# Two directional scans in one run: row subtraction on GpSimd, joins and inputs on TensorE in 64x64 tiles, one long linear scan per tile

## The edit

Both passes become one run of 128 steps. GpSimd does the row subtraction in place of VectorE, with the product now in SBUF. The join of the linear and the clamping scan, before on GpSimd, becomes one more product in TensorE's channel mix (weights and negated weights); the input of a tile is also finished by TensorE, with a negated identity. All of these matmuls are cut into four 64x64 tiles of 256 columns, one for each pair of row and partition half, and lines are laid out so that the four have different quadrants. The two linear scans of a tile become one of 512 elements, for which the first gate of the second row is set to 0. VectorE runs the horizontal scans one step ahead (two in the second half). The addition of the partial mix is always TensorE's, the final sum of GpSimd comes in two halves, each after a row, and three partial mixes stay in SBUF. Loads of x and stores of the partial mix are split into more DMAs.

```diff
     def load(self, sp, g):
-        self.pg.wait(sp, self.x_in[g % self.NX], 16 * (g // self.NX))
-        sp.dma_start(self.x_group(g), self.source[:, g * XG * F:(g + 1) * XG * F]).then_inc(self.x_in[g % self.NX], 16)
+        self.pg.wait(sp, self.x_in[g % self.NX], 64 * (g // self.NX))
+        dst = self.x_group(g).rearrange("p (n h w) -> p n h w", n=XG, h=2)
+        src = self.source[:, g * XG * F:(g + 1) * XG * F].rearrange("(h p) (n r w) -> h r p n w", h=2, n=XG, r=RF)
+        for r, half in itertools.product(range(RF), range(2)):
+            sp.dma_start(dst[r * (P // 2):(r + 1) * (P // 2), :, half, :], src[half, r]).then_inc(self.x_in[g % self.NX], 16)
     def wait(self, eng, g):
-        eng.wait_ge(self.x_in[g % self.NX], 16 * (g // self.NX + 1))
+        eng.wait_ge(self.x_in[g % self.NX], 64 * (g // self.NX + 1))
...
+        by_kind = self.sg.rearrange("p (f h d w) -> p f h d w", f=2, h=2, d=2)
+        nc.vector.memset(by_kind[:, 0, :, 1, 0:1], 0.0)
+        nc.vector.memset(by_kind[:, 1, :, 1, W - 1:W], 0.0).then_inc(self.opened, 1)
+        dve.wait_ge(self.opened, 1)
...
+    STEPS = 2 * NT
+    NU3, NS, NZ, NPT = 3, 4, 3, 4
     LEAD = 3
-    LAG = 2
-    GATE_BANKS = ((0, 1), (2, 3))
...
+    def tile_of(m):
+        return m if m < NT else STEPS - 1 - m
+    def order(m):
+        return (0, 1) if m < NT else (1, 0)
+    def phase_of(m):
+        return 0 if m < NT else 1
+    def x_banks(n):
+        return (6, 7) if n == 1 else (4, 5)
+    def mix_banks(m):
+        return (6, 7) if m < NT or m % 2 else (4, 5)
...
+                def store_part(m):
+                    sp.wait_ge(z_done, m + 1)
+                    zi, kept = z[m % NZ], NT - 1 - m
+                    if kept < KEPT:
+                        first, second = pt[(NT + kept) % NPT][:, 0, :], pt[(NT + kept) % NPT][:, 1, :]
+                    else:
+                        first, second = (rows_of(part, m)[:, r * W:(r + 1) * W] for r in range(RF))
+                    sp.dma_start(first, zi[:, 0, :]).then_inc(stored[m % NZ], 16)
+                    for half in range(2):
+                        sp.dma_start(second[HALVES[1 - half]], zi[HALVES[half], 1, :]).then_inc(stored[m % NZ], 16)
...
+                for i in range(NS):
+                    op = nc.vector.memset(dx[i][:, :, 0:W + 1:W], 0.0)
+                op.then_inc(zero_cols, 1)
                 def carry_row(m, a):
-                    i, r, at = m % ND, order[a], m * RF + a
-                    if not last and at == 0:
+                    i, r, at = m % NU3, order(m)[a], m * RF + a
+                    if a == 0:
+                        dve.wait_ge(gv_ready, m + 1)
+                    if at == 0:
                         return
-                    g = gate(m, 0)[:, r * W:(r + 1) * W]
...
+                    g = pg.ps[:, V_GATES[m % 2], r * W:(r + 1) * W]
+                    if m == NT and a == 0:
+                        dve.wait_ge(turned, 2 * 16)
+                        prev = turn[:, :]
                     else:
-                        op = nc.vector.scalar_tensor_tensor(carry_of(at), prev, 0.0, g, ALU.max, ALU.mult)
+                        dve.wait_ge(rows, at)
+                        prev = u[i][:, order(m)[0], :] if a else u[(m - 1) % NU3][:, order(m - 1)[1], :]
+                    if at == 1:
+                        op = nc.vector.tensor_tensor(carry[at % 2][:, :], prev, g, ALU.mult)
+                    else:
+                        op = nc.vector.scalar_tensor_tensor(carry[at % 2][:, :], prev, 0.0, g, ALU.max, ALU.mult)
                     op.then_inc(carried, 1)
-                def next_row(m, a):
...
+                def line(m, a):
+                    return a[:, ::-1] if m >= NT else a
+                def linear(m):
+                    i = m % NS
+                    if m < NT:
+                        dve.wait_ge(x_ready, m + 1)
+                    dve.wait_ge(gh_ready, m + 1)
+                    pg.wait(dve, mixed, m - NS + 1)
+                    nc.vector.tensor_tensor_scan(line(m, ncx[i][:].rearrange("p r w -> p (r w)")),
+                                                 line(m, pg.ps[:, H_GATES[m % 2]]),
+                                                 line(m, xs[tile_of(m)].rearrange("p r w -> p (r w)")),
+                                                 0.0, ALU.mult, ALU.add).then_inc(lined, 1)
                 def clamping(m, r):
-                    i = m % ND
...
+                    i = m % NS
+                    dve.wait_ge(lined, m + 1)
+                    body = slice(1, W) if m < NT else slice(0, W - 1)
+                    op = nc.vector.tensor_tensor_scan(line(m, dx[i][:, r, 1:W]),
+                                                      line(m, pg.ps[:, H_GATES[m % 2], r * W:(r + 1) * W][:, body]),
+                                                      line(m, ncx[i][:, r, body]), 0.0, ALU.mult, ALU.max)
                     if r == RF - 1:
                         op.then_inc(scans_done, 1)
...
-                def add_part(m):
...
+                def horizontal(m):
+                    linear(m)
+                    for r in range(RF):
+                        clamping(m, r)
+                horizontal(0)
+                for m in range(STEPS):
+                    ahead = m + 1 if m < NT else m + 2
+                    if m == NT:
+                        horizontal(NT + 1)
+                    carry_row(m, 0)
+                    if ahead < STEPS:
+                        linear(ahead)
+                    carry_row(m, 1)
+                    if ahead < STEPS:
+                        for r in range(RF):
+                            clamping(ahead, r)
...
-                def join(m):
...
+                def next_row(m, a):
+                    i, r, at = m % NU3, order(m)[a], m * RF + a
+                    x = xs[tile_of(m)][:, r, :]
+                    if a == 0:
+                        pg.wait(pool, clamped, m - NU3 + 1)
+                    if at == 0:
+                        pool.wait_ge(x_ready, 1)
+                        op = nc.gpsimd.tensor_scalar(u[i][:, r, :], x, -1.0, None, ALU.mult)
+                    else:
+                        pool.wait_ge(carried, at)
+                        op = nc.gpsimd.tensor_tensor(u[i][:, r, :], carry[at % 2][:, :], x, ALU.subtract)
+                    op.then_inc(rows, 1)
+                def sums(m, r):
+                    pool.wait_ge(raised, m - NT + 1)
+                    nc.gpsimd.tensor_tensor(z[m % NZ][:, r, :], z[m % NZ][:, r, :], xs[tile_of(m)][:, r, :], ALU.subtract
                                             ).then_inc(summed, 1)
-                if not last:
...
+                nc.gpsimd.tensor_scalar(minus[:, :], ident, -1.0, None, ALU.mult).then_inc(minus_done, 1)
+                for m in range(STEPS):
+                    for a in range(RF):
+                        next_row(m, a)
+                        if m >= NT + 2:
+                            sums(m - 2, a)
+                for m in range(STEPS - 2, STEPS):
+                    for r in range(RF):
+                        sums(m, r)
...
-                def spread(m):
+                def parts_of(m, d):
+                    tile = gate_parts.first if m < NT else parts_e
+                    return gate_parts.of_tile(tile, tile_of(m), d)
+                def pick(m):
+                    return gate_parts.pick_sb[0:GateParts.K, tile_of(m) % GateParts.SLOTS, :]
+                def gates_v(m):
+                    pg.wait(pe, carried, RF * (m - 1) - 1)
+                    if m == NT:
+                        pe.wait_ge(gates_turned, 16 * GateParts.LOADS)
+                    nc.tensor.matmul(pg.ps[:, V_GATES[m % 2]], pick(m), parts_of(m, 0), start=True, stop=True
+                                     ).then_inc(gv_ready, 1)
+                def gates_h(m):
                     pg.wait(pe, scans_done, m - 1)
-                    for d in range(2):
...
+                    if m == NT:
+                        pe.wait_ge(gates_turned, 16 * GateParts.LOADS)
+                    nc.tensor.matmul(pg.ps[:, H_GATES[m % 2]], pick(m), parts_of(m, 1), start=True, stop=True
+                                     ).then_inc(gh_ready, 1)
+                def transform(n):
+                    if n % XG == 0:
+                        lines.wait(pe, n // XG)
+                    pg.wait(pe, x_ready, n if n >= LEAD else n - 1)
+                    ew = pg.t("EW")
+                    for r in range(RF):
+                        for half in range(2):
+                            modes_r = slice(r * 2 * M, (r + 1) * 2 * M)
+                            nc.tensor.matmul(pg.ps[HALVES[half], x_banks(n)[r], 0:W], lines.V[modes_r, n, half, :],
+                                             ew[modes_r, r * W:(r + 1) * W], start=True, stop=False)
+                    if n == 0:
+                        pe.wait_ge(minus_done, 1)
+                    for r in range(RF):
+                        for half in range(2):
```

(130 more changed lines are left out.)

214 lines of the change are left out of this document (54 added, 160 removed).

## What the kernel has to compute

```python
def _dir_scan(xT, w_seq):
    def step(prev, xs):
        xr, wr = xs
        new = jnp.maximum(wr * prev + xr, 0.0)
        return (new, new)
    _, outs = jax.lax.scan(step, xT[0], (xT[1:], w_seq))
    return jnp.concatenate([xT[:1], outs], axis=0)
# layer 3, inp = group-normed x
w_up, w_down, w_left, w_right = jax.nn.sigmoid(weights)
uc, dc = scans over rows, from above and from below      # gates w_up, w_down
lc, rc = scans over columns, from the left and the right # gates w_left, w_right
ctx = jnp.concatenate([lc, rc, uc, dc], axis=1)
out = jnp.einsum('bkhw,ck->bchw', ctx, conv_w) + conv_b[None, :, None, None]
x = x + jnp.maximum(out, 0.0)
```

## Baseline

| | |
|---|---|
| time, median of 3 (lowest to highest) | 843.56 us (843.31 to 843.62) |
| profiled execution: span of the slowest core; of the 8 cores | 852.1 us; 835.0 to 852.1 us |
| VectorE, TensorE, GpSimd, ScalarE busy, whole span | 713.9, 696.9, 359.2, 413.1 us |
| pass `d`, 60 us from 500 us on: VectorE, TensorE, GpSimd, ScalarE busy | 60.0, 59.4, 41.3, 27.3 us |
| the same stretch: linear scans begun or running (two make a tile) | 33 |
| pass `e`, 60 us from 740 us on: VectorE, TensorE, GpSimd, ScalarE busy | 60.0, 48.3, 39.8, 28.8 us |
| GpSimd, mean of one: a 128x512 subtraction in pass `e`; a 128x512 operation of the wavelet phase (L1228) | 1.27 us; 1.18 us |
| idle time of VectorE at the start of pass `e` | 6.8 us |

### One profiled run, no edit

How to read it: one execution, slowest core, us unless ns; L and a number is a source line. 1 busy time by engine, 2 the same in 40 slices (tenths; PEclk the granted TensorE clock), 3 DMA queues, 4 the chain that set the end, 5 groups by cost and what they waited for, 6 DMA issues and landing times. The chain is left out here.

```text
span 852.1 us, 10338 instructions; the slowest of 8 cores (835.0 to 852.1 us)
## 1 busy us (share of the span) xinstructions
PE 696.9 (82%) x3196; PEld 266.0 (31%) x3196; DVE 713.9 (84%) x1504; ACT 413.1 (48%) x699; POOL 359.2 (42%) x296
## 2 busy tenths in 40 slices
PE   2896578998986488499999999998778877788775
PEld 0344563333331263123322222222232322322221
DVE  2664348889973877499999999998899999999995
ACT  1233321589868648334444444444254454444544
POOL 0001001122211100256777666665366666666665
PEclk9887667889987678678999999999799999999998
DMA  8996611345699849211334343311344344443443
GB/s 239 297 282 221 199 39 5 71 127 106 157 283 280 262 132 339 63 50 73 125 134 162 119 166 123 112 74 75 98 137 141 125 150 146 132 141 124 152 143 111
DMA packets 72694, 126.01 MB, mean 148 GB/s; under 512 B 6080, under 2 KB 40640, under 8 KB 70464
## 3 DMA queue, kind: packets, MB, share of 16 engines
q1 hardware_dynamic: 72256, 125.36, 48.0%
q10 hardware_dynamic: 384, 0.00, 0.0%
HBM read 72.52 MB, written 52.69 MB: 147 GB/s over the span
## 5 line engine op out<-in xcount | busy, mean ns | idle before, releaser
L1668 POOL TENSOR_TENSOR e_ncx<-e_ncx,e_dx 128x510 f32<-128x510 f32 x64 | 81.2, 1268 | 51.7 <-DVE e_dx L1630 51.7
L1676 POOL TENSOR_TENSOR images<-d_y,images 128x512 f32<-128x512 f32 x56 | 71.1, 1270 | 65.4 <-ACT d_y L1776 65.4
L1630 DVE TENSOR_TENSOR_SCAN e_dx<-ps,e_ncx 128x255 f32<-128x255 f32 x128 | 89.0, 695 | 0.0
L1630 DVE TENSOR_TENSOR_SCAN d_dx<-ps,d_ncx 128x255 f32<-128x255 f32 x128 | 88.5, 691 | 0.0
L1681 POOL TENSOR_TENSOR e_z<-e_z,images 128x512 f32<-128x512 f32 x56 | 70.9, 1267 | 38.3 <-ACT e_z L1782 38.3
L1756 ACT ACTIVATE e_cu<-e_u 128x512 f32<-128x512 f32 x64 | 40.0, 626 | 91.0 <-DVE e_u L1611 91.0
L1668 POOL TENSOR_TENSOR d_ncx<-d_ncx,d_dx 128x510 f32<-128x510 f32 x64 | 81.0, 1265 | 5.6 <-DVE d_dx L1630 5.6
L1756 ACT ACTIVATE d_cu<-d_u 128x512 f32<-128x512 f32 x63 | 39.7, 631 | 87.3 <-DVE d_u L1611 87.3
L1703 PE MATMUL ps<-images,picks 96*128 96x512 bf16 x128 | 39.8, 395 | 50.6 <-DVE e_dx L1630 47.4
L1712 PE MATMUL ps<-tab,images 128*64 128x512 f32 x256 | 73.7, 659 | 8.2 <-PEq L660 8.2
L1621 DVE TENSOR_TENSOR_SCAN e_ncx<-ps,images 128x256 f32<-128x256 f32 x112 | 77.9, 696 | 0.0
(11 more groups left out here) (205 smaller groups left out, 1264.6 us busy)
## 6 DMA issues: line engine op xcount, KB each, us to landing
images<-in_x SPq DMA_DIRECT2D x16, 1024.0 KB, 14.3
s_x<-images SPq DMA_DIRECT2D x16, 1024.0 KB, 10.6
s_part<-d_z SPq DMA_DIRECT2D x64, 256.0 KB, 2.0
images<-s_part SPq DMA_DIRECT2D x64, 256.0 KB, 2.9
out<-e_z SPq DMA_DIRECT2D x64, 256.0 KB, 3.1
images<-s_x SPq DMA_DIRECT2D x14, 1024.0 KB, 5.4
images<-in_L_real SPq DMA_DIRECT2D x8, 512.0 KB, 11.5
images<-in_L_imag SPq DMA_DIRECT2D x8, 512.0 KB, 13.8
```

What stands on the lines that cost most here:

```text
L1630: op = nc.vector.tensor_tensor_scan(line(dx[i][:, r, body]), line(gate(m, 1)[:, r * W:(r + 1) * W][:, body]), line(ncx[i][:, r, body]), 0. ...
L1668: nc.gpsimd.tensor_tensor(ncx[i][:, :, body], ncx[i][:, :, body], dx[i][:, :, body], ALU.subtract).then_inc(joined, 1)
L1676: nc.gpsimd.tensor_tensor(xs[m], y[m % 2][:], xs[m], ALU.subtract).then_inc(x_ready, 1)
```

## A guess before measuring

TensorE was to bound the first pass (15 us gained), GpSimd the second (26 us); with the pause 48 us, at the bounds' better ends about 85, likeliest 58, hence 785 us, from 752 to 825.

## Measured

Change in run time: -10.6%.

The changed kernel takes 754.01 us, median of 4 runs (752.91 to 755.29), against 843.59 us before: a ratio of 0.8938 with a 95% interval of 0.8916 to 0.8960, or 89.6 us less. The profiled execution spans 751.1 us on its slowest core, 745.0 to 751.1 us over the cores.

A forecast was written before the change was run, and what follows sets the result against it.

The forecast's parts named there:

- the pause between the passes: Between the two passes: VectorE's pause of 6.8 us would go too.
- VectorE's step: Both passes: two products, two clamping scans and one long scan, near 3.0 us; alone, 84 to 92 us saved over 128 steps.
- TensorE would take part of the gain: First pass: five 64x64 groups of 0.53 to 0.65 us plus gates need likely 3.4 us a step, giving 15 us.
- Wrong by a little: GpSimd: Second pass: four 256-element operations of 0.7 to 0.9 us make likely 3.35 us a step, giving 26 us.
- two losses that did not come: TensorE holding the first-pass gain to 15 us, and GpSimd holding the second-pass gain to 26 us.
- The rival for a slower end: TensorE: quadrants overlap two at a time, 1.07 us a group, steps 5.9 and 4.8 us, near 1050 us; slower: chance 0.10.

## Looking back

### Why the prediction was right in its direction and too small in its gain

The forecast was 785 us with a range of 752 to 825; the kernel took 754.0 us, 2 us inside the low edge. The gain was 89.6 us where 58 had been forecast.

**Main cause.** The gain comes from VectorE, which sets the step in both passes, before and after: it is busy for 59.9 to 60.0 of 60 us in each pass. Two row subtractions per tile left it, the two linear scans became one, and the addition of the partial mix that it did for every fourth tile of the second pass went; its step fell from 3.64 us in the first pass and 3.75 us in the second to 2.93 us. 64 times 0.71 and 64 times 0.82 are 98 us, and with the pause between the passes down from 6.8 to 2 us the scans became 103.5 us shorter. The subtractions are the main part: in the trace of before one takes 0.31 to 0.32 us from its start to the next, which is some 81 us for two in each of 128 steps. With the two subtractions put back on VectorE the kernel took 885.0 us, above the 843.6 us of before, and the first-pass step was 3.80 us. That run prices them too high: one subtraction stands right ahead of its reader (0.2 us a step), and in the second pass, with product and input both in SBUF, the other is stretched beside GpSimd (0.4 us a step). With the long linear scan cut in two again the step grew by 0.04 us and the scans by 6.1 us. The sixteen additions, at 0.58 us from start to start, are an estimate of 9 us from the trace. The run of both passes in one, the scans ahead of their step and the partial mixes kept in SBUF were not tried alone.

**Right: VectorE's step.** The prediction added up start-to-start times and got near 3.0 us and a saving of 84 to 92 us if VectorE alone decided, plus the pause. It measured 2.93 us and 98 us; the long scan takes 1.14 us and not 1.17.

**Wrong: that TensorE would take part of the gain.** The prediction put a group of four 64x64 matmuls at 0.53 to 0.65 us and the first-pass step at 3.4 us, a gain of 15 us there where 45 us came. It read busy times, 0.61 to 0.66 us for such a group in the changed kernel, in which one group still drains while the next one runs. From start to start a group takes 0.43 to 0.48 us (0.59 us ahead of the gate matmuls), about half of the 0.85 us of a full 128x128 matmul of 512 columns, and does half of its multiplications: nothing is lost by the cutting. The Trainium skill, "TensorEngine Tiling (Array Packing)", 64x64 Mode, lists four such tiles, one for each pair of input and output half; by these times the trace agrees that four are in the array at once. Five groups and the two gate matmuls come to 2.93 us from start to start, no more than VectorE's step. With four of these matmuls left out, 0.43 us of work per tile, the kernel took 751.7 us and its scans 383.6 us against 382.7: TensorE did not set the step, though the profile called it 100% busy. By these starts it has next to nothing to spare in the first pass; that it came out just below what would have taken part of the gain is luck, which no step of the prediction foresaw.

**Wrong by a little: GpSimd.** The prediction took 0.7 to 0.9 us for 256 elements and 3.35 us for the second-pass step, a gain of 26 us there where 52 us came, with a fixed part near 0.4 us per instruction read from another operation. An instruction lasts 0.73 us, and back to back one starts 0.69 us after the other, so that four hold GpSimd for 2.76 of 2.93 us; by 0.73 us for 256 elements and 1.28 for 512 the fixed part is 0.18 us. GpSimd is busy for 57.6 of 60 us and does not set the step. How the four are ordered matters more than their sum: with the output subtraction in one instruction of 1.28 us instead of two of 0.73, less work in all, the kernel took 777.7 us where the kernel before took 853.4, a ratio of 0.913 against 0.894, and the second-pass step was 3.19 us, since the next row waited behind it.

**Missed: the late start.** The new layout loads each group of input lines by four DMAs over 64 partitions in runs of 1 KB, and the prediction put this at nothing. Ahead of the scans the core moved 230 GB/s in place of 286, the DMA engines being full, and the scans began at 356.6 us where they would have begun at 345.0. With one DMA over 128 partitions and long runs (and with the values of x in other partitions than the computation wants) the kernel took 745.7 us, a ratio of 0.8828 (0.8787 to 0.8868) against 0.8938 (0.8916 to 0.8960). Some 9 us of the gain were given back here. That is also why the time lies inside the range: two losses that did not come were covered in part by one that nobody had counted, and without it the kernel would have ended below 752 us. The Trainium skill, "DMA: Bandwidth & Descriptors", Rules for kernel authors, advises one 128-partition transfer instead of two to disjoint halves; the runs agree in direction, though the length of the runs and the number of DMAs changed with it.

**The rival for a slower end** was that the quadrants overlap only in pairs, with 1.07 us a group. They do not, at 0.43 to 0.48 us. With the mix alone back in full matmuls the step was 4.23 us and the kernel took 891.4 us in its one run, so it is the tiling that lets TensorE take the joins of the linear and the clamping scan, which GpSimd did before. What the tiling would bring without the joins was not run.

### What to carry to other kernels

Add up a pipelined engine's step from start to start, not from busy times: an engine can show 100% busy and not set the step. The test is to take some of its work away and see whether the time follows; how much more it could take shows only when work is added. When work moves off the engine that sets the step, look at three things on the receiving side: its fixed cost per instruction, where in its order the new work stands, and what layout it forces on the loads. Short instructions between the links of a recurrence can beat one long one, although their sum is larger.

### What the runs showed of the hardware

- VectorE's subtraction of two 128x256 operands in SBUF, in the kernel that had it put back, took 0.40 us with GpSimd idle and 0.78 us while GpSimd ran one of the same kind; with one operand in PSUM, as in the kernel before, it took 0.42 us with GpSimd 66% busy. The Trainium skill, "SBUF — State Buffer", Who interferes with whom, says that such an instruction with both inputs in SBUF contends with GpSimd's reads; the trace agrees. In the changed kernel every recurring VectorE instruction reads one operand from PSUM, and none is stretched: the product takes 0.39 us with GpSimd at work and without.
- GpSimd's subtraction took 0.73 us for 256 elements per partition and 1.28 us for 512: about 0.18 us is paid per instruction, by the line through the two. Back to back they start 0.69 and 1.23 us apart.
- A scan on VectorE costs 2.2 to 2.3 ns an element: 1.14 us from start to start for 512, 0.59 us for 255.
- Four 64x64 fp32 matmuls of 256 columns in four quadrants start their followers after 0.43 to 0.48 us, a full 128x128 one of 512 columns after 0.85 us.
